# A hybrid convolution and attention network on one core: the spectral stage written out, with the next pair's transposes made inside the current one

## The chip, the cores and the metric

The kernel runs on one core of one Trainium2 chip. Five compute engines matter here: PE (TensorE: matmuls, with its weight loads shown as PEld), DVE (VectorE), ACT (ScalarE), POOL (GpSimd) and SP (SyncE, used here to start DMAs). The metric is the device time of one execution in microseconds (us), taken as the median of repeated runs.

## The reference, cut to what matters

An input of 8 images of 64 channels and 32x32 positions (1024 tokens each) passes through a non-local block, four convolution passes, a windowed attention, the spectral block, a linear attention and a block of experts, with residual additions and normalisations between them. The change concerns the spectral block alone:

```
def _compute_spectral(u, sigma, phi, Mpp, Mpm):
    U_plus, U_minus = _stu_conv(phi, u, PADDED_SL)
    s = sigma ** SIGMA_POW
    out = jnp.einsum('btkd,k,kde->bte', U_plus, s, Mpp)
    out = out + jnp.einsum('btkd,k,kde->bte', U_minus, s, Mpm)
    return out

def _compute_ar_u(Mu, u):
    sl = u.shape[1]
    out = jnp.zeros(u.shape[:2] + (Mu.shape[-1],), dtype=u.dtype)
    for i in range(Mu.shape[0]):
        ui = jnp.pad(u, ((0, 0), (i, 0), (0, 0)))[:, :sl]
        out = out + jnp.einsum('btd,de->bte', ui, Mu[i])
    return out
...
for i, frac in enumerate((1, 2, 4, 8)):
    xi = x[:, :T // frac]
    si = _stu(xi, sigma, phi, M_u[i], M_phi_plus[i], M_phi_minus[i])
    ...
```

Each image is convolved causally along its 1024 tokens with 16 filters (`U_plus` and `U_minus` differ by the sign of every other token). Each of the 16 results is then mixed across the 64 channels by a 64x64 matrix. To this comes an autoregressive part: the tokens shifted by 0, 1 and 2 places, each times a 64x64 matrix. The matrices depend on which eighth, quarter or half of the sequence a token lies in, since four scales with sequences of 1, 1/2, 1/4 and 1/8 of the length are added up.

## The kernel before, in words

The stages run one after another, each in a block of its own that all engines enter together; the spectral stage (`spectral_stage`, L1019 to L1175) lies between its own layer norm and the loading of the expert weights. The input of the stage is `m.normed`: 4 groups (`G`) of two images each, called pairs here, with 2x64 channels on 128 partitions and 1024 tokens along the free axis.

For each pair `g` the stage does the following, in a hardware loop (`Fori`) on each engine:

- POOL copies the pair's tokens in reverse order into `u` (L1062), as soon as the taps of the pair before have been issued and done (`ar_ok`).
- PE transposes `u` in eight 128x128 pieces (L1078) into the first bank of each filter accumulator `f_ps[0]` and `f_ps[1]`. ACT rounds the result to f16 (L1139), DVE subtracts to get the low f16 half (L1160); both go to `ut`, of which there is one.
- ACT copies the two images apart, to the two diagonal quarters of the zeroed tile `apart` (L1136), and PE does the three autoregressive taps on it into the output accumulator `o_ps` (L1092): three passes of 8 matmuls each with K = 128 rows and 64 output columns. The first of them waits for `o_c`, the addition of the previous pair's output to `x` by DVE (L1174); the last also waits for `ut_c`.
- An inner loop `j` of 8 turns handles two filters a turn. `filtered(j, n)` (L1107) convolves with one filter: for each of two images 18 matmuls with f16 operands, twelve with 512 columns and six with 256, into `f_ps[b]`. DVE copies the upper 64 partitions' half and ACT the other half, shifted by one token, to `sums[n]` (L1169, L1146). DVE also copies the filter's mixing table from `m.mix` to `mixk[n]` (L1167). `mixed(j, n)` (L1118) multiplies `sums[n]` by that table into `o_ps`: 8 matmuls in f32, each shown as two passes, two at a time on the two 64-column halves of the array. The order on PE in a turn is filtered, filtered, mixed, mixed.

All f32 matmuls in the trace appear twice for each call, once for each pass.

`out_of` gives the place in `o_ps` for a segment of tokens and a parity, `tokens` and `turned` the views of `ut` and of the transposed tiles, `SEGMENTS` the four stretches of tokens with weights of their own.

Behind the stage the next block starts with `expert_load` by SP, and only then the next layer norm.

Of the kernel before, what the change touches and what calls it, by code (L numbers as in the profile page):

```python
# [999 lines left out]

FILTERS = 16
# [17 lines left out]
def spectral_stage(nc, m):  # L1019

    KP = FILTERS // 2
    with ExitStack() as ctx:
        sb, pb, sem = open_pools(nc, ctx)
        u = sb("sp_u", [P, T])
        apart = sb("sp_apart", [P, 2, AR - 1 + T])
        ut = sb("sp_ut", [P, PIECES16, 2, SPANS, 2, C], F16)
        sums = [sb(f"sp_sums{k}", [P, 2, T]) for k in range(2)]
        mixk = [sb(f"sp_mix{k}", [P, SCALES, 2, C]) for k in range(2)]
        f_ps = [pb(f"sp_f{b}", [P, T]) for b in range(2)]  # L1040
        o_ps = pb("sp_o", [P, 2, 2, T // 4])
        (u_ok, apart_ok, ut_hi, ut_ok, ut_c, f_ok, f_act, f_dve, mk_ok, mix_ok, ar_ok, o_c, zero, first_ok) = (sem("st_" + n) for n in (
            "u", "apart", "ut_high", "ut", "ut_taken", "filtered", "taken_act", "taken_dve", "mix_in", "mixed", "ar_done", "added", "zeroed", "first"))
# [6 lines left out]
        def tokens(piece, i):  # L1050

            return ut[:, piece, :, 2 * i:2 * i + 2, :, :].rearrange("p b i a c -> p b (i a) c")

        def turned(i):
            return f_ps[i][:, 0:BANK].rearrange("p (i b c) -> p b i c", b=2, c=C)

        with nc.Block() as block:
            @block.gpsimd
            def _(pool):
                with pool.Fori(0, G) as g:  # L1060
                    pool.wait_ge(ar_ok, g + 1)
                    nc.gpsimd.tensor_copy(u[:, ::-1], m.normed[:, ds(g * (T // 128), T // 128), :].rearrange("p n t -> p (n t)")).then_inc(u_ok, 1)  # L1062

            @block.tensor
            def _(pe):
                pe.sem_inc(mix_ok, 2)
                pe.sem_inc(ar_ok, 1)
                pe.wait_ge(first_ok, 1)
                pe.wait_ge(m.table_in, 16 * PIECES16 * FILTERS)
                with pe.Fori(0, G) as g:  # L1070
                    pe.wait_ge(u_ok, g + 1)

                    pe.wait_ge(f_act, g * (2 * FILTERS) + 2)
                    pe.wait_ge(f_dve, g * (2 * FILTERS) + 2)
                    for i in range(SPANS):
                        for par in range(2):
                            first = SPAN * (SPANS - 1 - i) + 1 - par
                            mm = nc.tensor.transpose(f_ps[i // 2][:, (i % 2) * SPAN + par * P:(i % 2) * SPAN + (par + 1) * P],  # L1078
                                                     u[:, first:first + SPAN - 1:2], m.ident[:, :])
                        mm.then_inc(ut_ok, 1)  # L1080

                    pe.wait_ge(apart_ok, g * 2 + 2)
                    pe.wait_ge(o_c, g + 1)
                    opened = set()
                    for tap in range(AR):
                        if tap == AR - 1:
                            pe.wait_ge(ut_c, g * 2 + 2)
                        for seg, (lo, cnt) in enumerate(SEGMENTS):
                            for par in range(2):
                                first = AR - 1 - tap + lo + par  # L1090
                                bank = (lo // (T // 2), par)
                                mm = nc.tensor.matmul(out_of(lo, cnt, par), m.ar[:, SCALES - 1 - seg, tap * C:(tap + 1) * C],  # L1092
                                                      apart[:, :, first:first + cnt - 1:2], start=bank not in opened, stop=False, skip_group_check=True)
                                opened.add(bank)
                    mm.then_inc(ar_ok, 1)

                    def filtered(j, n):
                        for b in range(2):

                            pe.wait_ge(f_act, g * (2 * FILTERS) + j * 4 + (2 * n + b + 1))  # L1100
                            pe.wait_ge(f_dve, g * (2 * FILTERS) + j * 4 + (2 * n + b + 1))
                            for half in range(2):
                                spans = [i for i in range(SPANS) if i * SPAN < (half + 1) * BANK]
                                for i in spans:
                                    lo = max(half * BANK, i * SPAN)
                                    for hu, hf in PRODUCTS:
                                        mm = nc.tensor.matmul(f_ps[b][:, lo:(half + 1) * BANK], ut[:, hu, b, i, :, :].rearrange("p a c -> p (a c)"),  # L1107
                                                              m.hankel[:, hf, ds(j * 2 + n, 1), lo - i * SPAN:(half + 1) * BANK - i * SPAN].rearrange("p k t -> p (k t)"),
                                                              start=(i == 0 and (hu, hf) == PRODUCTS[0]), stop=(i == spans[-1] and (hu, hf) == PRODUCTS[-1]))
                            mm.then_inc(f_ok, 1)  # L1110

                    def mixed(j, n):
                        pe.wait_ge(mk_ok, g * FILTERS + j * 2 + (n + 1))
                        pe.wait_ge(f_act, g * (2 * FILTERS) + j * 4 + (2 * n + 2 + 2))
                        pe.wait_ge(f_dve, g * (2 * FILTERS) + j * 4 + (2 * n + 2 + 2))
                        for seg, (lo, cnt) in enumerate(SEGMENTS):
                            for par in range(2):
                                mm = nc.tensor.matmul(out_of(lo, cnt, par), mixk[n][:, SCALES - 1 - seg, par, :], sums[n][:, :, lo + par:lo + cnt:2],  # L1118
                                                      start=False, stop=False, skip_group_check=True)
                        mm.then_inc(mix_ok, 1)  # L1120

                    with pe.Fori(0, KP) as j:
                        filtered(j, 0)
                        filtered(j, 1)
                        mixed(j, 0)
                        mixed(j, 1)

            @block.scalar
            def _(act):
                act.sem_inc(f_act, 2)  # L1130
                act.wait_ge(zero, 1)
                with act.Fori(0, G) as g:
                    act.wait_ge(ar_ok, g + 1)
                    source = m.normed[:, ds(g * (T // 128), T // 128), :].rearrange("p n t -> p (n t)")
                    for b in range(2):
                        nc.scalar.copy(apart[HALF[b], b, AR - 1:], source[HALF[b], :]).then_inc(apart_ok, 1)  # L1136
                    act.wait_ge(ut_ok, g * 4 + 4)
                    for i in range(2):
                        nc.scalar.copy(tokens(0, i), turned(i)).then_inc(ut_hi, 1)  # L1139
# [809 lines left out]
```

## Time and profile before

| | us |
|---|---|
| Median of 3 runs | 1521.3 (1521.09 to 1521.32) |
| The profiled execution | 1520.63 |
| Its span, first to last instruction | 1518.9 |
| PE busy | 1362.2 (90%) |
| PE weight loads busy | 871.6 (57%) |
| DVE busy | 629.4 (41%) |
| ACT busy | 591.5 (39%) |
| POOL busy | 176.7 (12%) |
| Mean granted clock of PE | 0.953 |

The times are microseconds from the start of the span. The spectral stage reaches from 755.4 to 1339 us and is the longest of the kernel. Busy matmuls overlap each other by the way their ends are modelled, so two rows of a busy PE are compared by their starts. In the rows, "x" is a count of instructions, "mean ns" the mean of one, "idle before" the idle time of the engine ahead of it and what ended it. A granted clock of 1.00 is 2.4 GHz, 0.5 is 1.2 GHz.

### The profile page before, as it was taken

How to read it: one execution, taken by the hardware profiler on the slowest of the kernel's cores; microseconds unless marked ns; L12 is line 12 of the kernel's file. 1: busy time of each engine (PE TensorE's matmuls, PEld its weight loads, DVE VectorE, ACT ScalarE, POOL GpSimd, SP SyncE). 2: the span in 40 equal slices, each digit the busy share in tenths (PEclk: the TensorE clock that was granted, in tenths of full speed). 3: DMA queues.
4: the chain of work that ended last, by engine and by line, in shares of the span. 5: the costliest groups of instructions: out<-in, count | busy, mean ns of one | idle time of the engine just before them, and what ended most of it. 6: DMA issues, size and time to landing. Idle time of an engine off the chain costs nothing. (4 is left out here: it accounts for less than half of the span.)

```text
span 1518.9 us, 27460 instructions
## 1 busy us (share of the span) xinstructions
PE 1362.2 (90%) x10754; PEld 871.6 (57%) x10754; DVE 629.4 (41%) x942; ACT 591.5 (39%) x1029; POOL 176.7 (12%) x175
## 2 busy tenths in 40 slices
PE   8999968889886899999699999999999999948767
PEld 5223357778775777777555555555555555536444
DVE  3981131121113677777532332333332323335662
ACT  3986742225674444444522222222222222223350
POOL 4000029400003222222100000000000000003000
PEclk9979979999998899999999999999999999979978
DMA  4900000000006000000000000000000000040001
GB/s 105 112 1 1 1 3 0 0 0 0 0 0 222 2 2 2 2 2 2 1 1 0 0 0 0 0 0 0 0 0 0 0 0 0 0 112 1 0 1 56
DMA packets 34302, 23.91 MB, mean 16 GB/s; under 512 B 24653, under 2 KB 28781, under 8 KB 34237
## 3 DMA queue, kind: packets, MB, share of 16 engines
q1 hardware_dynamic: 33853, 21.92, 6.6%
q10 hardware_dynamic: 384, 1.07, 0.3%
q8 instruction: 48, 0.79, 0.2%
q14 instruction: 17, 0.14, 0.0%
HBM read 20.80 MB, written 2.18 MB: 15 GB/s over the span
## 5 line engine op out<-in xcount | busy, mean ns | idle before, releaser
L1107 PE MATMUL sp_f<-hankel,sp_ut 128*128 x2304 | 420.9, 344 | 0.0
L1107 PEld LDWEIGHTS sp_f<-hankel,sp_ut 128*128 128x128 f16 x2304 | 222.8, 98 | 216.8 <-issue 27.6
L1146 ACT COPY sp_sums<-sp_f 64x1023 f32<-64x1023 f32 x128 | 129.0, 1008 | 428.5 <-PE sp_f L1107 428.5
L1169 DVE COPY sp_sums<-sp_f 64x1024 f32<-64x1024 f32 x128 | 155.3, 1213 | 91.8 <-PE sp_f L1107 91.8
L1167 DVE COPY sp_mix<-mix 128x512 f32 x64 | 27.4, 427 | 282.5 <-PE sp_f L1107 282.5
L1118 PE MATMUL sp_o<-sp_sums,sp_mix 128*64 128x128 f32 (+2 forms) x1024 | 123.7, 392 | 0.0
L502 PE MATMUL convv<-runningv,toeplitz 128*128 128x128 f32 x610 | 86.6, 289 | 15.0 <-DVE runningv L519 14.9
L502 PEld LDWEIGHTS convv<-runningv,toeplitz 128*128 128x128 f32 x610 | 75.0, 193 | 26.6 <-DVE runningv L519 26.6
L502 PE MATMUL convh<-runningh,toeplitz 128*128 128x128 f32 x610 | 84.3, 285 | 4.3 <-DVE runningh L519 1.2
L1118 PEld LDWEIGHTS sp_o<-sp_sums,sp_mix 128*64 128x64 f32 x1024 | 63.1, 134 | 37.5 <-issue 15.5
L801 POOL TENSOR_TENSOR win_probs<-win_probs,win_inv 128x1024 f32<-128x1024 f32 x32 | 60.8, 1901 | 186.5 <-DVE win_inv L969 186.5
L502 PEld LDWEIGHTS convh<-runningh,toeplitz 128*128 128x128 f32 x610 | 74.2, 192 | 13.2 <-DVE runningh L519 13.2
L355 ACT ACTIVATE nl_spent<-nl_ps,nl_max 128x1024 bf16<-128x1024 f32 x64 | 71.3, 1115 | 9.1 <-DVE nl_max L404 9.0
L362 ACT ACTIVATE cols<-nl_ps 128x1024 f32<-128x1024 f32 x64 | 62.1, 1021 | 29.5 <-PE nl_ps L266 29.5
L404 DVE TENSOR_REDUCE nl_max<-nl_ps 128x1 f32<-128x1024 f32 x64 | 72.8, 1219 | 0.0
L840 PEld LDWEIGHTS s_ps<-pieces,queries 64*128 64x128 f32 x512 | 62.9, 196 | 14.4 <-issue 14.4
L231 PE MATMUL nl_ps<-mix 32*128 32x512 f32 x128 | 68.6, 705 | 2.8 <-ACT nl_spent L355 2.3
L233 PE MATMUL nl_ps<-nl_phi_b,nl_theta_b 32*128 32x512 f32 x128 | 68.6, 705 | 0.0
L955 DVE TENSOR_REDUCE win_max<-s_ps 128x16 f32<-128x1024 f32 x32 | 39.2, 1224 | 68.5 <-PE s_ps L840 68.5
L840 PE MATMUL s_ps<-pieces,queries 64*128 64x64 f32 x512 | 67.4, 284 | 0.0
L840 PE MATMUL s_ps<-pieces_swapped,queries 64*128 64x64 f32 x512 | 67.0, 284 | 0.0
L919 ACT ACTIVATE win_probs_t<-t_ps 128x512 f32<-128x512 f32 x32 | 19.1, 597 | 113.3 <-PE t_ps L852 113.3
(309 smaller groups left out, 1860.8 us busy)
## 6 DMA issues: line engine op xcount, KB each, us to landing
hankel<-phi_rows SPq DMA_DIRECT2D x32, 256.0 KB, 6.8
ex_w<-in_L_ffn_weight SPq DMA_DIRECT2D x1, 2080.0 KB
m_plus<-in_L_ffn_M_phi_plus SPq DMA_DIRECT2D x2, 1024.0 KB, 13.9
m_minus<-in_L_ffn_M_phi_minus SPq DMA_DIRECT2D x2, 1024.0 KB, 16.6
out<-x SPq DMA_DIRECT2D x8, 256.0 KB, 3.3
x<-in_x ACTq DMA_DIRECT2D x2, 512.0 KB, 8.0
x<-in_x SPq DMA_DIRECT2D x2, 512.0 KB, 9.2
ar<-in_L_ffn_M_u SPq DMA_DIRECT2D x2, 192.0 KB, 3.4
```

Of the source, the lines that this page charges most:

```text
L231: nc.tensor.matmul(slots(s)[j][:, 0:BANK], theta[q][rows_of(im), k * P:(k + 1) * P], phi[q][rows_of(im), 0:BANK], start=True, stop=True)
L233: nc.tensor.matmul(slots(s)[j][:, BANK:T], theta_b[far, q, k * P:(k + 1) * P], phi_b[far, q, :], start=True, stop=True).then_inc(s_ok, 1)
L355: nc.scalar.activation(spent[j][:, :], slots(s)[j][:, :], ACT.Exp, bias=nmax[:, q, k, im:im + 1], accum_out=rsum[:, q, k, im:im + 1]).then ...
L362: nc.scalar.activation(probs_t[u % 2][:, 2 * pair:2 * pair + 2, :].rearrange("p a n -> p (a n)"), ring[j % 3][:, :], ACT.Exp).then_inc(p_o ...
L404: nc.vector.tensor_reduce(nmax[:, q, k, im:im + 1], slots(s)[j][:, :], axis=AX.X, op=ALU.max, negate=True).then_inc(mx_ok, 1)
L502: mm = nc.tensor.matmul(conv[odd][:, :, :], m.toeplitz[:, wn, s, :], running[1 - odd][:, :, s:s + PAIRS], start=False, stop=(s == SHIFTS - 1))
L801: nc.gpsimd.tensor_tensor(whole, whole, rinv[:, :].to_broadcast([P, NT, KEYS]), ALU.mult).then_inc(n_ok, 1)
L840: mm = nc.tensor.matmul(s_ps[:, r, p, place(w), :], queries[HALF[r], p, w, :, :].rearrange("p h n -> p (h n)"), keys, start=False, stop=(p ...
L1107: mm = nc.tensor.matmul(f_ps[b][:, lo:(half + 1) * BANK], ut[:, hu, b, i, :, :].rearrange("p a c -> p (a c)"), m.hankel[:, hf, ds(j * 2 + ...
L1118: mm = nc.tensor.matmul(out_of(lo, cnt, par), mixk[n][:, SCALES - 1 - seg, par, :], sums[n][:, :, lo + par:lo + cnt:2], start=False, stop= ...
L1146: nc.scalar.copy(sums[n][HALF[1], b, 1:T], f_ps[b][HALF[1], 0:T - 1]).then_inc(f_act, 1)
L1169: nc.vector.tensor_copy(sums[n][HALF[0], b, :], f_ps[b][HALF[0], :]).then_inc(f_dve, 1)
```

## The change

The three hardware loops are replaced by Python loops, so that the program of each engine is straight code over 64 steps (`STEPS`: 4 pairs of 16 filters). In it:

- PE's order is `filtered(n)`, then `mixed(n - 1)`, for every step n; in step 1 of a pair `nearest(g)` comes between them, and after step 8 (`PREP_AT`) of a pair `prepare(g + 1)`, the transposes of the next pair.
- The transposes go to accumulator banks of their own (`t_ps`), and `ut` is doubled. ACT's rounding and DVE's subtraction of the next pair come ahead of their copies of step 9.
- The three taps become two passes: the tile `near` holds an image on its lower 64 partitions and the same image one token later on the upper 64, so that the first pass (K = 128, weights `near_w`) does taps 0 and 1; the second (K = 64) does tap 2 from the lower half. POOL fills `near` with four 64-partition copies for each pair and builds `near_w` with two small copies at the start, after a memset; ACT's copies and DVE's large memset of `apart` are gone.
- `mixed` reads `m.mix` in place; DVE's copies to `mixk` are gone.
- DVE adds the output of a pair after its copies of step 0 of the next pair.

```diff
+    STEPS = G * FILTERS
+    PREP_AT = FILTERS // 2
+    PAD = AR - 1
-        apart = sb("sp_apart", [P, 2, AR - 1 + T])
-        ut = sb("sp_ut", [P, PIECES16, 2, SPANS, 2, C], F16)
+        near = sb("sp_near", [P, 2, PAD + T])
+        near_w = sb("sp_near_w", [P, SCALES, C])
+        ut = [sb(f"sp_ut{k}", [P, PIECES16, 2, SPANS, 2, C], F16) for k in range(2)]
-        mixk = [sb(f"sp_mix{k}", [P, SCALES, 2, C]) for k in range(2)]
+        t_ps = pb("sp_t", [P, T])
...
+                nc.gpsimd.memset(near[:, :, 0:PAD + 1], 0.0).then_inc(zero, 1)
+                pool.wait_ge(zero, 1)
+                for half in range(2):
+                    nc.gpsimd.tensor_copy(near_w[HALF[half], :, :], m.ar[HALF[half], :, half * C:(half + 1) * C]).then_inc(zero, 1)
+                    pool.wait_ge(zero, half + 2)
+                for g in range(G):
+                    if g:
+                        pool.wait_ge(turned_ok, g)
+                    nc.gpsimd.tensor_copy(u[:, ::-1], source(g)).then_inc(u_ok, 1)
+                    pool.wait_ge(u_ok, g + 1)
+                    if g:
+                        pool.wait_ge(near_done, g)
+                    for b in range(2):
+                        for tap in range(2):
+                            nc.gpsimd.tensor_copy(near[HALF[tap], b, PAD + tap:PAD + T], source(g)[HALF[b], 0:T - tap]).then_inc(near_ok, 1)
+                            pool.wait_ge(near_ok, 4 * g + 2 * b + tap + 1)
...
+                def filtered(n):
+                    g, k = n // FILTERS, n % FILTERS
+                    if k == 0:
+                        pe.wait_ge(ut_lo, 2 * g + 2)
+                    for b in range(2):
+                        if n:
+                            pe.wait_ge(f_act, 2 * n - 1 + b)
+                            pe.wait_ge(f_dve, 2 * n - 1 + b)
...
+                    if g:
+                        pe.wait_ge(o_c, g)
                     opened = set()
+                    for seg, (lo, cnt) in enumerate(SEGMENTS):
+                        for par in range(2):
+                            bank = (lo // (T // 2), par)
+                            nc.tensor.matmul(out_of(lo, cnt, par), near_w[:, SCALES - 1 - seg, :], near[:, :, PAD + lo + par:PAD + lo + cnt:2],
+                                             start=bank not in opened, stop=False, skip_group_check=True)
+                            opened.add(bank)
+                    for seg, (lo, cnt) in enumerate(SEGMENTS):
+                        for par in range(2):
+                            mm = nc.tensor.matmul(out_of(lo, cnt, par), m.ar[HALF[0], SCALES - 1 - seg, PAD * C:AR * C], near[HALF[0], :, lo + par:lo + cnt:2],
+                                                  start=False, stop=False, skip_group_check=True)
+                    mm.then_inc(near_done, 1)
...
+                prepare(0)
+                pe.wait_ge(m.table_in, 16 * PIECES16 * FILTERS)
+                for n in range(STEPS):
+                    g, k = n // FILTERS, n % FILTERS
+                    filtered(n)
+                    if k == 1:
+                        nearest(g)
+                    if n:
+                        mixed(n - 1)
+                    if k == PREP_AT and g + 1 < G:
+                        prepare(g + 1)
+                mixed(STEPS - 1)
...
+                for n in range(STEPS):
+                    if n % FILTERS == PREP_AT + 1 and n // FILTERS + 1 < G:
+                        low(n // FILTERS + 1)
+                    for b in range(2):
+                        dve.wait_ge(f_ok, 2 * n + b + 1)
+                        if n >= 2:
+                            dve.wait_ge(mix_ok, n - 1)
+                        nc.vector.tensor_copy(sums[n % 2][HALF[0], b, :], f_ps[b][HALF[0], :]).then_inc(f_dve, 1)
+                    if n % FILTERS == 0 and n:
+                        add(n // FILTERS - 1)
+                add(G - 1)
```

## Rows read from the trace of the kernel before

**Rows 1.** The costliest groups of the page: the filters, the mixing and the two copies.
```profile
L1107 PE MATMUL sp_f<-hankel,sp_ut 128*128 x2304 | 420.9, 344 | 0.0
L1146 ACT COPY sp_sums<-sp_f 64x1023 f32<-64x1023 f32 x128 | 129.0, 1008 | 428.5 <-PE sp_f L1107 428.5
L1169 DVE COPY sp_sums<-sp_f 64x1024 f32<-64x1024 f32 x128 | 155.3, 1213 | 91.8 <-PE sp_f L1107 91.8
L1118 PE MATMUL sp_o<-sp_sums,sp_mix 128*64 128x128 f32 (+2 forms) x1024 | 123.7, 392 | 0.0
```

**Rows 2.** Busy time by stretch: window and length, five engines, granted clock, DMA share, GB/s.
```profile
755.00:766.10 11.10, 8.21 (x56) 5.08 (x56) 3.12 (x5) 3.17 (x4) 1.04 (x1) 0.85 0.01 1
766.10:901.20 135.10, 135.10 (x834) 71.47 (x832) 44.30 (x48) 34.34 (x34) 1.04 (x1) 1.00 0.00 0
901.20:911.60 10.40, 8.43 (x58) 5.33 (x56) 4.05 (x6) 1.07 (x2) 0.00 (x0) 0.84 0.00 0
...
1046.70:1055.50 8.80, 6.85 (x58) 4.39 (x56) 4.05 (x6) 1.07 (x2) 0.00 (x0) 1.00 0.00 0
...
1190.50:1200.90 10.40, 8.45 (x58) 5.07 (x56) 4.05 (x6) 1.07 (x2) 0.00 (x0) 0.84 0.00 0
1200.90:1336.00 135.10, 135.10 (x834) 71.48 (x832) 44.30 (x48) 32.27 (x32) 0.00 (x0) 1.00 0.00 0
```

**Rows 3.** Timeline between the second and third pair: start, length, engine, line, operation, count.
```profile
1046.74 1.22 PE L1078 MATMUL sp_f<-ident,sp_u 128*128 128x128 f32 x8
1046.97 2.80 DVE L1174 TENSOR_TENSOR x<-sp_o,x 64x512 f32 x4 [2.75 <-PE sp_o L1118]
...
1049.92 5.70 PE L1092 MATMUL sp_o<-sp_apart,ar 128*64 128x128 f32 x48 [1.95 <-DVE x L1174]
```

**Rows 4.** Timeline at the start of the stage, up to the first filter.
```profile
755.45 1.04 POOL L1062 COPY sp_u<-normed 128x1024 f32 x1 [24.18 <-PEq L1067]
...
757.81 1.82 PE L1078 MATMUL sp_f<-ident,sp_u 128*128 128x128 f32 x8 [3.72 <-DVE sp_sums L1153]
...
760.30 1.29 DVE L1160 TENSOR_TENSOR sp_ut<-sp_f,sp_ut 128x512 f16<-128x512 f32 x2 [2.93 <-ACT sp_ut L1139]
...
766.16 1.04 PE L1107 MATMUL sp_f<-hankel,sp_ut 128*128 x5
```

**Rows 5.** Timeline of PE alone in short windows, from filters to mixing and back.
```profile
778.61 0.60 PE L1107 MATMUL sp_f<-hankel,sp_ut 128*128 x3
779.04 0.27 PE L1107 MATMUL sp_f<-hankel,sp_ut 128*128 x1
779.25 0.33 PE L1118 MATMUL sp_o<-sp_sums,sp_mix 128*64 128x128 f32 x2
779.41 0.40 PE L1118 MATMUL sp_o<-sp_sums,sp_mix 128*64 128x128 f32 x4
780.21 0.62 PE L1118 MATMUL sp_o<-sp_sums,sp_mix 128*64 128x512 f32 x2
780.65 0.62 PE L1118 MATMUL sp_o<-sp_sums,sp_mix 128*64 128x512 f32 x2
782.47 0.62 PE L1118 MATMUL sp_o<-sp_sums,sp_mix 128*64 128x512 f32 x2
783.02 0.39 PE L1107 MATMUL sp_f<-hankel,sp_ut 128*128 x1
```

**Rows 6.** Window attention: PE from 64-row tiles to 128 rows and 64 columns.
```profile
531.70 0.27 PE L840 MATMUL s_ps<-pieces,queries 64*128 64x64 f32 x1
531.90 0.33 PE L859 MATMUL z_ps<-win_heads_t,win_vo 128*64 128x128 f32 x2
```

**Rows 7.** POOL's groups from 200 to 420 us: its nearest small copy.
```profile
L626 POOL COPY x<-rows 64x64 f32<-64x64 f32 x4 | 1.2, 288 | 56.1 <-SPq L492 56.0
```

**Rows 8.** Straight code in the window attention: busy time by stretch, and its instruction queue.
```profile
515.00:730.00 215.00, 201.18 (x3118) 167.21 (x3118) 154.79 (x232) 98.46 (x146) 55.77 (x30) 1.00 0.01 2
...
q8 instruction: 27, 0.44, 0.8%
```

More of the change, by code:

```diff
@@ L997, in _ @@
                 add(LAST)
+TILES = T // P
 FILTERS = 16
@@ L1083, in _ @@
-                    pe.wait_ge(o_c, g + 1)
-                    opened = set()
[L1085 to L1126, printed above, removed]
+                    mm.then_inc(turned_ok, 1)
+                def filtered(n):
[6 more added lines that the diff above has]
+                            pe.wait_ge(f_dve, 2 * n - 1 + b)
+                        for half in range(2):
+                            spans = [i for i in range(SPANS) if i * SPAN < (half + 1) * BANK]
+                            for i in spans:
+                                lo = max(half * BANK, i * SPAN)
+                                for hu, hf in PRODUCTS:
+                                    mm = nc.tensor.matmul(f_ps[b][:, lo:(half + 1) * BANK], ut[g % 2][:, hu, b, i, :, :].rearrange("p a c -> p (a c)"),
+                                                          m.hankel[:, hf, k, lo - i * SPAN:(half + 1) * BANK - i * SPAN],
+                                                          start=(i == 0 and (hu, hf) == PRODUCTS[0]), stop=(i == spans[-1] and (hu, hf) == PRODUCTS[-1]))
+                        mm.then_inc(f_ok, 1)
@@ new lines, in mixed @@
+                def mixed(n):
+                    k = n % FILTERS
+                    pe.wait_ge(f_act, 2 * n + 2)
+                    pe.wait_ge(f_dve, 2 * n + 2)
+                    for seg, (lo, cnt) in enumerate(SEGMENTS):
+                        for par in range(2):
+                            mm = nc.tensor.matmul(out_of(lo, cnt, par), m.mix[:, k, SCALES - 1 - seg, par, :], sums[n % 2][:, :, lo + par:lo + cnt:2],
+                                                  start=False, stop=False, skip_group_check=True)
+                    mm.then_inc(mix_ok, 1)
@@ L1179 @@
+                add(G - 1)
 HEAD_DIM = C // HEADS
-TILES = T // P
 def norm_stage(nc, m, tag):
```

94 lines of the change are left out of this document (39 added, 55 removed).

## The prediction, made before the changed kernel ran

> **What bounds the kernel now.** I read the costliest groups first [rows 1]: the filters' matmuls (L1107) and the mixing (L1118) hold PE for over 540 us, a third of the kernel. ACT and DVE, which empty the filter banks, take 1008 and 1213 ns for a half and then wait for the next filter (428.5 and 91.8 us of idle time ended by L1107). So PE is late and the others wait for it. Then the stage by stretches [rows 2]. Within a pair PE has no idle time at full clock: 135.1 us of 135.1, 834 matmuls, and the same in the last pair as in the first. Between the pairs lie stretches of 10.4, 8.8 and 10.4 us, and 11.1 us ahead of the first filter. The stage is thus four times 135.1 plus these; the filters run from 766.1 to 1336.0, which is 569.9 = 540.4 + 29.6 with rounding. After the stage every engine enters the next block together, so what PE saves here comes off the end in full.
>
> The timeline of one of the stretches [rows 3] shows what it is made of: transposes, 1.22 us; 1.95 us in which PE waits for DVE's addition (2.80 us) to clear the accumulator; three taps, 5.70 us, 1.90 a pass. In the first and third of these stretches the granted clock is 0.84, in the second 1.00 [rows 2]: after the same wait of about 2 us PE twice fell to 1.2 GHz for a while and once did not. That is the 1.6 us by which they differ.
>
> **The change part by part.**
>
> *The three stretches between pairs go:* -29.6 us (10.4 + 8.8 + 10.4) [rows 2]. The addition now runs beside the filters of step 1: DVE finishes it some 4.8 us after `mixed` of the last step starts (1.9 us of mixing and 2.8 of addition), and its next copy is due after 1.9 + 3.3 us, when the first image's half filter is done. Fits, with 0.4 us to spare, and PE asks for the cleared accumulator only after a whole further filter of 6.5 us. If DVE were late here it would push a copy that itself has over 3 us of slack, since `f_ps[0]` is wanted again only after the other image. The rounding and subtraction for the next pair (under 2.5 us together [rows 4]: the sequence from the transposes' end at 759.63 to 761.59 was 1.96) stand ahead of step 9's first copy, due 3.3 us after the transposes; they fit too. POOL's copy of `u` and its four copies for `near` (about 1 us each, by the 1.04 of [rows 4]) have 13 us in the first pair before `nearest` and over 100 us in the others. All these are hidden, and cost nothing while the cover of 3.3 us for each image stands.
>
> *What returns inside the pairs.* Transposes three times: 1.22 us each plus one further switch of tile shape, 0.1: 4.0 in all; they lose perhaps 0.15 of that to overlap with their neighbours, so 3.6 to 4.0, I take 3.8. `nearest` four times: two passes of 1.90 [rows 3] and a further switch of shape on either side of the 64-row pass, 0.1 each: 4.0 with the entry, and four times that is 15.8. The trace has no pass of this kind with K = 64 into 64 columns in this place; from below it is half (0.95, if two row halves could run together, which the code here doesn't ask for), from above a pass and a half. A switch from 64-row tiles to 128 rows and 64 columns is in the trace: 0.20 us from start to start [rows 6], where such a matmul otherwise takes 0.11. So 1.90 + 0.2 is the value I take.
>
> *The mixing is now split.* Before, two mixings stood together, 32 times; now 63 blocks each stand between two filters. The price of a change-over is in [rows 5]. From the last filter matmul (779.04) to the first mixing (779.25) are 0.21 us, while the filter matmul ahead of it (the third of the group that ends at 779.21, 0.27 long, so started at 778.94) was followed after 0.10: 0.10 lost. The first mixing pair takes 0.16 (779.25 to 779.41) where the trace's next take 0.11: 0.05. Back again: 782.47 to 783.02 is 0.55, where two such passes follow each other in 0.44 (780.21 to 780.65): 0.11. Together 0.26 for a round trip. There are 31 more of them: 31 x 0.26 = +8.1 us. This is the term that speaks against the change, and it lies on PE alone with nothing to hide it. Bounds: 0.20 (the two gaps alone) gives 6.2; 0.40 (both matmuls' full recorded tails, 0.27 and 0.62 less the steps of 0.11 and 0.44, exposed) gives 12.4.
>
> The Trainium skill, TensorEngine Tiling (Array Packing), section Key Properties, says that changing the tiling mode, as against the tile, drains the TensorE. The rows agree in kind, and put 0.1 us on a side. By that rule alone each of the 31 new round trips is a loss, whatever the loops save; it is the base of the slower rival below.
>
> *The table read in place, the register work of the loops:* nothing. DVE's copy to `mixk` (0.43 us) lay in DVE's idle time, and PE shows no idle time in a pair [rows 2], so address arithmetic and branches were hidden in full. From below zero too: no row has PE waiting for them.
>
> *The start of the stage.* Before, the first filter starts at 766.16, behind the taps; `ut` was ready at 760.30 + 1.29 = 761.59 [rows 4]. POOL now has a memset and two small copies ahead of `u`. A 64x64 copy takes 0.29 [rows 7], one of 1024 elements 1.04 [rows 4]; 256 elements thus about 0.44, so the prelude is 0.15 to 0.3 + 2 x 0.44 + three waits of about 0.06, some 1.3 us. `u` is then ready at 757.8 instead of 756.5. PE waited until 757.81 for DVE's memsets anyway, so the transposes start about then, 0 to 0.3 later. First filter at 761.6 to 762.0: -4.3 us. But PE now idles about 2 us between transposes and filters, just after an idle time of 3.7. After the waits of 2 us between pairs the clock fell two times in three; I take it that it does here: +1.6 (the difference of the stretches above). Net -2.7; without the fall -4.3.
>
> *The sum:* -29.6 + 3.8 + 15.8 + 8.1 - 2.7 = -4.6 us. Against the profiled execution, 1520.63, that is 1516.0; its span is 1518.9, with 1.7 around it that stays. The median of the runs is 1521.3, 0.7 above the profiled one. Against it I get 1516.7, and with the clock staying up 1515.1. I put down 1516.
>
> **The rivals.** What a measurement of this kernel can tell from no change is about 0.2%, 3.0 us.
>
> *Slower: the switches cost more when each mixing stands alone.* Two mixings back to back may have hidden part of the change-over, and what a single one costs can't be seen in a trace that has none. If a round trip of the new kind costs more than 0.26, all 63 pay it: the saving of 4.6 is gone at 0.26 + 4.6/63 = 0.33, and the kernel is slower by 3 us from 0.38. At 0.45 it gives 63 x 0.19 = 12 more: 1528. Against it: the gaps within [rows 5] are seen at both ends of a block that was as full as before, and the window attention pays the same 0.2 from start to start in blocks of 16 [rows 6]. Chance 0.07.
>
> *Straight code must be fetched.* The loop's body stayed in the engine; now PE alone runs some 2 x 3500 instructions once each. If each delivery of code held PE up by 0.3 us, the gain would be gone, at 28 or so deliveries (7000 instructions by 256, an estimate from 27 deliveries for the window attention's 2 x 3118 on PE and a few hundred elsewhere [rows 8]): 1524 at 0.3, more beyond. Against it: that attention ran twice as many matmuls per us (3118 in 215 us) as the filters do (834 in 135), in straight code, at 201 us busy of 215. Chance 0.06.
>
> *No change to be measured.* The same terms with the prelude of POOL longer, `nearest` at 4.5 and a round trip at 0.32: -4.6 + 0.5 + 2 + 2 = about 0, 1521. In smaller part the same happens where the clock falls differently in later stages, which start at another moment: each fall is worth 1.6. Chance 0.2.
>
> *More gained:* the clock doesn't fall, the round trip is 0.20 and the short pass overlaps its neighbours: -4.6 - 1.6 - 2 - 2 = -10, 1511. Chance 0.17. *That the change doesn't do what it says*, that is, PE still waits at the pair's end because the addition or the rounding comes late: 2 us three times, 1522; it falls in the two cases above.
>
> **How the numbers follow.** The forecast, 1516, has a chance of 0.50. With the gain of over 3.0 us from it and from "more" (0.50 + 0.17, and a little of the third case): faster 0.70; of the two slower rivals (0.13) about a third would stay within 3.0 us: same 0.21, slower 0.09. The range goes from 1511.5 (more gained) to 1520.5 (nearly no change); it leaves out the slower ones and half of the third case.
>
> **What would show it.** Right: within a pair the mean step (one filter of 36 matmuls, one mixing of 16) is 8.56 us (135.1/16 = 8.44, and half of 0.26 more); no idle time of PE at the pairs' ends; the first filter at about 762; `nearest` 3.9 us; the last mixing ends 4 to 6 us earlier relative to the stage's start. Wrong: a step of over 8.65 (the switches), irregular gaps of PE ended by "issue" (code), waits ended by the addition, the subtraction or POOL's `near`, or a stage start behind 763.

## The result and the profile after

The changed kernel takes 1512.5 us (median of 9 runs, 1509.5 to 1517.4) where the kernel before takes 1521.1 (median of the 9 runs beside them). The ratio is 0.9952, with a 95% interval of 0.9936 to 0.9967: 7.3 us less, give or take 2.4. It goes by the means, 1512.9 and 1520.2, and leaves out one of the nine runs before the change, which took 2987.3 us; so it is smaller than the 8.6 between the medians. A second series of the same two kernels gave 0.9959 (0.9940 to 0.9979). The forecast was 1516, which is 5.3 below the 1521.3 that it started from, with a range of 1511.5 to 1520.5.

The profiled execution has a span of 1511.9 us against 1518.9. Its page:

```profile
PE 1360.8 (90%) x10690; PEld 858.5 (57%) x10690; DVE 605.9 (40%) x877; ACT 582.3 (39%) x1021; POOL 194.2 (13%) x194
...
L1098 PE MATMUL sp_f<-hankel,sp_ut 128*128 128x512 f16 (+1 forms) x2304 | 429.1, 345 | 2.1 <-DVE sp_ut L1170 2.1
...
L1190 DVE COPY sp_sums<-sp_f 64x1024 f32<-64x1024 f32 x128 | 155.8, 1217 | 388.8 <-PE sp_f L1098 388.8
...
L1129 PE MATMUL sp_o<-sp_sums,mix 128*64 128x128 f32 (+2 forms) x1024 | 129.5, 393 | 0.0
```

The filters (now L1098) and the mixing (L1129) are the groups of [rows 1]. Idle time of PE before the filters is 2.1 us in all, and it belongs to the very first of them. DVE has lost its copies of the table and waits for PE all the longer, 388.8 us.

Only the spectral stage was changed, so the stage is what is to be compared. I take it from the end of ACT's last copy of the norm stage (L690) to the start of DVE's last additions. First the kernel before, then the one after, the timelines of ACT and DVE there:

```profile
754.12 0.59 ACT L690 COPY normed<-backs 128x512 f32<-128x512 f32 x1 [0.25 <-PE backs L674]
...
1336.20 2.80 DVE L1174 TENSOR_TENSOR x<-sp_o,x 64x512 f32 x4 [2.70 <-PE sp_o L1118]
```
```profile
752.09 0.58 ACT L690 COPY normed<-backs 128x512 f32<-128x512 f32 x1 [0.58 <-PE backs L674]
...
1328.24 2.80 DVE L1177 TENSOR_TENSOR x<-sp_o,x 64x512 f32<-64x512 f32 x4 [2.56 <-PE sp_o L1129]
```

Before: 1336.20 - 754.71 = 581.5 us. After: 1328.24 - 752.67 = 575.6. The stage is 5.9 us shorter. The other 1.1 of the 7.0 in the span is from stages that nobody touched: the norm ends 2.0 earlier, and what follows the addition takes 1.0 longer. Among the traces of this study, all with the same code ahead of the stage, the end of that norm lies anywhere from 750.4 to 756.5 us. The stage lengths below are therefore the sharper measure. They are of one trace each; the timed ratios say whether a difference is there in other runs too.

Inside the stage, a place with the transposes of the next pair (timeline of PE and its neighbours, after):

```profile
838.89 2.03 PE L1129 MATMUL sp_o<-sp_sums,mix 128*64 128x128 f32 x16
...
840.84 1.23 PE L1081 MATMUL sp_t<-ident,sp_u 128*128 128x128 f32 x8
...
841.91 6.65 PE L1098 MATMUL sp_f<-hankel,sp_ut 128*128 128x512 f16 x36
842.11 1.07 ACT L1153 CAST sp_ut<-sp_t 128x512 f16<-128x512 f32 x2 [2.11 <-PE sp_t L1081]
...
842.73 1.29 DVE L1170 TENSOR_TENSOR sp_ut<-sp_t,sp_ut 128x512 f16<-128x512 f32 x2 [2.51 <-ACT sp_ut L1153]
845.35 1.01 ACT L1163 COPY sp_sums<-sp_f 64x1023 f32<-64x1023 f32 x1 [2.17 <-PE sp_f L1098]
...
848.49 2.03 PE L1129 MATMUL sp_o<-sp_sums,mix 128*64 128x128 f32 x16
```

Rounding and subtraction are over at 844.02, and the next copies are due at 845.35: they fit with 1.3 us to spare. From the start of one step to that of the next are 848.49 - 838.89 = 9.60 us here, and 8.55 in a step without transposes, so these cost 1.05. The first `nearest`:

```profile
775.05 2.04 PE L1114 MATMUL sp_o<-sp_near,sp_near_w 128*64 128x128 f32 x16
...
777.02 2.05 PE L1119 MATMUL sp_o<-sp_near,ar 64*64 64x128 f32 x16
...
779.00 2.03 PE L1129 MATMUL sp_o<-sp_sums,mix 128*64 128x128 f32 x16
```

Two passes, 1.97 and 1.98 us. And the start of the stage, as timeline and as busy time by stretch (columns as in [rows 2]):

```profile
752.94 0.10 POOL L1054 MEMSET sp_near<- 128x6 f32 x1 [22.59 <-POOLq L654]
...
754.02 1.04 POOL L1062 COPY sp_u<-normed 128x1024 f32<-128x1024 f32 x1
...
755.11 1.98 PE L1081 MATMUL sp_t<-ident,sp_u 128*128 128x128 f32 x8 [3.06 <-POOL sp_u L1062]
...
759.18 15.94 PE L1098 MATMUL sp_f<-hankel,sp_ut 128*128 128x512 f16 x72 [2.09 <-DVE sp_ut L1170]
```
```profile
745.00:751.20 6.20, 4.48 (x35) 3.63 (x34) 5.83 (x14) 4.50 (x12) 0.00 (x0) 1.00 0.00 0
751.20:752.70 1.50, 0.85 (x4) 0.45 (x3) 0.00 (x0) 0.89 (x2) 0.00 (x0) 0.51 0.00 0
752.70:759.20 6.50, 2.00 (x9) 1.63 (x10) 1.38 (x4) 1.07 (x2) 5.83 (x8) 0.50 0.00 0
759.20:764.90 5.70, 5.70 (x16) 2.15 (x17) 0.00 (x0) 0.00 (x0) 1.28 (x2) 0.50 0.01 3
764.90:770.00 5.10, 5.10 (x31) 2.93 (x30) 2.43 (x2) 2.01 (x2) 0.00 (x0) 1.00 0.00 0
```

PE ran at 1.2 GHz from 751.2 to 764.9, and 5.7 us of that lie under the filters: 16 matmuls there, then 31 in the next 5.1. The clock fell while PE was still at the last transposes of the norm stage, 1.4 us before that stage ended and ahead of the idle times of 3.06 and 2.09 us. So neither the stage's new code nor its idle time brought on the fall. The kernel before, in its trace, came out of the norm at 2.4 GHz and was low for a shorter time and later:

```profile
745.00:758.10 13.10, 7.65 (x60) 6.46 (x59) 10.01 (x21) 7.93 (x18) 1.04 (x1) 1.00 0.00 0
758.10:761.50 3.40, 3.32 (x22) 2.52 (x22) 1.20 (x2) 2.60 (x4) 0.00 (x0) 0.50 0.02 5
```

The traces of this study thus enter the stage in two ways, and stage lengths are best compared within one. With the clock already low, 1.4 to 1.9 us before the norm's end and for 13.7 us in all, come both traces of the changed kernel and those of twos, late transposes, three passes, table copied and fours. With the clock still up at the norm's end come the kernel before, its loops written out, PE kept busy and reversal first. The last two kernels of the table below came with it low as well, but only for 6.8 us.

### The profile page after: what moved, and what is told of

It reads as the page before. It is cut to its first block and busy times, and to the rows that moved or that the text cites. A ratio compares the mean times of both kernels' runs of the same rounds, so it can differ in the third digit from the quotient of the medians.

```text
span 1511.9 us, 26170 instructions
## 1 busy us (share of the span) xinstructions
PE 1360.8 (90%) x10690; PEld 858.5 (57%) x10690; DVE 605.9 (40%) x877; ACT 582.3 (39%) x1021; POOL 194.2 (13%) x194
## 3 DMA queue, kind: packets, MB, share of 16 engines
q10 hardware_dynamic: 384, 1.07, 0.3%
## 5 line engine op out<-in xcount | busy, mean ns | idle before, releaser
L1098 PE MATMUL sp_f<-hankel,sp_ut 128*128 128x512 f16 (+1 forms) x2304 | 429.1, 345 | 2.1 <-DVE sp_ut L1170 2.1
L1098 PEld LDWEIGHTS sp_f<-hankel,sp_ut 128*128 128x128 f16 x2304 | 221.2, 98 | 243.6 <-ACT sp_sums L1163 44.4
L1190 DVE COPY sp_sums<-sp_f 64x1024 f32<-64x1024 f32 x128 | 155.8, 1217 | 388.8 <-PE sp_f L1098 388.8
L1129 PE MATMUL sp_o<-sp_sums,mix 128*64 128x128 f32 (+2 forms) x1024 | 129.5, 393 | 0.0
L1129 PEld LDWEIGHTS sp_o<-sp_sums,mix 128*64 128x64 f32 x1024 | 60.1, 134 | 27.2 <-issue 16.2
L840 PEld LDWEIGHTS s_ps<-pieces_swapped,queries 64*128 64x128 f32 x512 | 62.5, 196 | 0.0
## 6 DMA issues: line engine op xcount, KB each, us to landing
m_plus<-in_L_ffn_M_phi_plus SPq DMA_DIRECT2D x2, 1024.0 KB, 13.7
```

Of the source, the lines that this page charges most:

```text
L840: mm = nc.tensor.matmul(s_ps[:, r, p, place(w), :], queries[HALF[r], p, w, :, :].rearrange("p h n -> p (h n)"), keys, start=False, stop=(p ...
L1098: mm = nc.tensor.matmul(f_ps[b][:, lo:(half + 1) * BANK], ut[g % 2][:, hu, b, i, :, :].rearrange("p a c -> p (a c)"), m.hankel[:, hf, k, l ...
L1129: mm = nc.tensor.matmul(out_of(lo, cnt, par), m.mix[:, k, SCALES - 1 - seg, par, :], sums[n % 2][:, :, lo + par:lo + cnt:2], start=False, ...
L1190: nc.vector.tensor_copy(sums[n % 2][HALF[0], b, :], f_ps[b][HALF[0], :]).then_inc(f_dve, 1)
```

## The experiments

The theory: PE bounds the stage, and the gain is the balance of five terms: the wait at the pairs' ends (with the falls of the clock behind it), a pass of the taps, the start of the stage, the low clock there, and against them a fixed price for every change between filters and mixing. The rivals: the loops' going is what pays; the copy of the table matters; the change-over is a wait for ACT's or DVE's copy.

All kernels are the changed one with one edit, unless it says otherwise. "Stage" is measured as above, "ratio" is to the kernel before in the same series.

| kernel | stage, us | against after | ratio (95% interval) |
|---|---|---|---|
| before | 581.5 | +5.9 | 1 |
| after | 575.6, again 575.4 | 0 | 0.9952, again 0.9959 |
| mixings in twos | 567.5 | -8.1 | 0.9924 (0.9904 to 0.9944) |
| transposes late | 585.2 | +9.7 | 1.0026 (1.0011 to 1.0041) |
| three 64-row passes | 582.1 | +6.6 | 1.0005 (0.9991 to 1.0018) |
| table copied | 575.3 | -0.2 | 0.9968 (0.9946 to 0.9990) |
| PE kept busy | 572.0 | -3.6 | 0.9961 (0.9940 to 0.9982) |
| reversal first | 573.6 | -2.0 | one run only, 1509.4 us |
| mixings in fours | 563.3 | -12.3 | 0.9883 (0.9845 to 0.9922) |
| loops of before written out | 579.3 | +3.8 | 0.9992 (0.9977 to 1.0007) |
| all three: fours, busy, reversal first | 561.0 | -14.6 | 0.9872 (0.9845 to 0.9899) |
| the same, with the load beside | 560.8 | -14.8 | 0.9762 (0.9731 to 0.9793) |

**Mixings in twos.**

```diff
-                    if n:
-                        mixed(n - 1)
+                    if n % 2:
+                        mixed(n - 1)
+                        mixed(n)
...
-                mixed(STEPS - 1)
```

> The changed kernel with one thing undone: the mixings stand in twos again (filter, filter, mixing, mixing), all else stays. Theory (each change-over between filter and mixing costs PE a fixed 0.22 to 0.26 us for the round trip): 31 to 32 round trips fewer, a pair of filters takes 16.88 instead of 17.11 us, and the stage is 7 to 8 us shorter than in the changed kernel; about 1505, ratio to the kernel before 0.990. Rival (the change-over is a wait for ACT's or DVE's copy, which the order filter, mixing hides and the order in twos exposes): the pair of filters stays at 17.1 or gets longer, ratio 0.995 or above.

```profile
782.90 13.15 PE L1098 MATMUL sp_f<-hankel,sp_ut 128*128 128x512 f16 x72
...
799.76 1.58 PE L1098 MATMUL sp_f<-hankel,sp_ut 128*128 128x512 f16 x8
```

Two filters and two mixings take 799.76 - 782.90 = 16.86 us, as before the change, against 2 x 8.554 = 17.11 in it. The difference of 0.25 is the price of one round trip. 31 of them are 7.8, and the transposes, which now stand between two filters, take 0.96 instead of 1.07 three times; together 8.1, and the stage is 8.1 shorter. The order in twos made it faster, so the change-over is no wait that the single order would hide.

Is it the change of tile shape that costs, or the change from f16 to f32 operands, which comes with it? The same trace has a filter followed by the transposes, which are f32 too but keep the 128*128 shape:

```profile
833.48 6.66 PE L1098 MATMUL sp_f<-hankel,sp_ut 128*128 128x512 f16 x36
839.98 1.12 PE L1081 MATMUL sp_t<-ident,sp_u 128*128 128x128 f32 x8
840.93 6.65 PE L1098 MATMUL sp_f<-hankel,sp_ut 128*128 128x512 f16 x36
847.51 0.68 PE L1129 MATMUL sp_o<-sp_sums,mix 128*64 128x128 f32 x8
```

From the start of a filter to the transposes are 6.50 us, as between the starts of two filters, and from the start of one to the mixing 6.58. And in the changed kernel a mixing takes 1.96 from start to start, whether the f16 filter or the f32 transposes follow. So the time is lost with the shape, and not with the number format.

**Mixings in fours**, with four sum tiles, `nearest` in step 3 of a pair, and the waits on `mix_ok` moved by two:

```diff
-        sums = [sb(f"sp_sums{k}", [P, 2, T]) for k in range(2)]
+        sums = [sb(f"sp_sums{k}", [P, 2, T]) for k in range(4)]
...
-                    if n:
-                        mixed(n - 1)
+                    if n % 4 == 3:
+                        for done in range(n - 3, n + 1):
+                            mixed(done)
...
```

> The changed kernel with the mixings in fours (four filters, four mixings), which takes four sum tiles in place of two. Theory (fixed cost of 0.22 us for each round trip between filter and mixing): 48 round trips fewer than in the changed kernel, 10.7 us shorter in the stage, and 3.6 us shorter than with mixings in twos; four filters and four mixings take 33.5 us. Rival (at the fourth mixing PE waits for the copy of the filter just done, or something else gives out): no better than in twos.

```profile
797.22 26.14 PE L1098 MATMUL sp_f<-hankel,sp_ut 128*128 128x512 f16 x144
...
830.69 4.61 PE L1098 MATMUL sp_f<-hankel,sp_ut 128*128 128x512 f16 x25
```

33.47 us for four filters and four mixings, where four steps of the changed kernel take 34.22. That is 0.75 for three round trips, 0.25 each again. My 10.7 had been worked out with 0.22 and 48 round trips. There are 47 fewer (63 blocks of mixings become 16), 11.8 us at 0.25; the transposes between two filters give 0.3, and the low clock cost 0.2 less in this trace: 12.3, as measured. Three orders on the same line: the price is fixed, per round trip, and additive.

**Transposes late**: the next pair's transposes go ahead of the last filter's mixing, as near the pair's end as the order allows.

```diff
-                    if k == PREP_AT and g + 1 < G:
+                    if k == FILTERS - 1 and g + 1 < G:
```

ACT's and DVE's halves of it move to the first step of the next pair.

> The changed kernel with the transposes of the next pair made ahead of the last mixing of a pair instead of after step 8, so that the first filter of the next pair waits for the rounding and the subtraction. Theory (what the early transposes save is the wait for ACT and DVE, 2 us three times, and the fall of PE's clock behind it): 6 us longer than the changed kernel with the clock up, up to 11 with a fall after each wait. Of the wait the last mixing may hide nothing, as it stands ahead of the transposes in time in half. Rival (the saving comes from the taps and the addition alone): within 1 us of the changed kernel.

```profile
899.76 1.23 PE L1081 MATMUL sp_t<-ident,sp_u 128*128 128x128 f32 x8
902.99 3.59 PE L1098 MATMUL sp_f<-hankel,sp_ut 128*128 128x512 f16 x11 [2.00 <-DVE sp_ut L1170]
```
```profile
903.20:907.00 3.80, 3.80 (x13) 1.62 (x12) 0.00 (x0) 0.00 (x0) 0.00 (x0) 0.56 0.02 4
...
1194.00:1198.00 4.00, 4.00 (x14) 1.71 (x13) 0.12 (x1) 0.13 (x1) 0.00 (x0) 0.60 0.01 4
```

PE waits 2.0 us for the subtraction at each of three pairs' ends, 902.99 - 899.76 = 3.23 from the start of the transposes to the filter instead of 1.07: 6.5 us together. At two of the three ends the granted clock then fell (0.56 and 0.60 in these stretches), 1.7 each. 6.5 + 3.4 = 9.9, and 9.7 were measured. This one edit undoes the whole gain and more: the kernel is slower than the one before.

**Three 64-row passes** for the taps instead of one pass of 128 rows and one of 64:

```diff
+                    for tap in range(AR):
+                        for seg, (lo, cnt) in enumerate(SEGMENTS):
+                            for par in range(2):
+                                bank, first = (lo // (T // 2), par), PAD - tap + lo + par
+                                mm = nc.tensor.matmul(out_of(lo, cnt, par), m.ar[HALF[0], SCALES - 1 - seg, tap * C:(tap + 1) * C], near[HALF[0], :, first:first + cnt - 1:2],
...
```

> The changed kernel with the taps as three passes of K = 64 rows, each from the lower half of the tile, in place of one pass of 128 rows and one of 64. Theory (a pass costs PE 1.9 us whatever its rows, and POOL's building of the tile is hidden): 4 x 1.9 = 7.6 us, less one change of tile shape four times (0.4), so 7.2 longer than the changed kernel. Rival (a pass of 64 rows is cheaper than one of 128): 2 to 5 us longer.

```profile
776.10 5.71 PE L1115 MATMUL sp_o<-sp_near,ar 64*64 64x128 f32 x48
781.75 2.03 PE L1126 MATMUL sp_o<-sp_sums,mix 128*64 128x128 f32 x16
```

5.65 us for three passes of 64 rows; in [rows 3] three passes of 128 rows took 5.62 (1049.92 to the filter at 1055.54). The rows don't matter, the passes do: 5.65 - 3.95 = 1.70, four times 6.8, and 6.6 were measured (7.2 were expected, with 1.9 for a pass). Taps 0 and 1 in one pass are worth as much as the whole gain, so that this kernel stands at 1.0005.

**Table copied**: DVE's copies of the mixing table put back.

```diff
+                        if b == 0:
+                            nc.vector.tensor_copy(mixk[n % 2][:, :, :, :].rearrange("p s a e -> p (s a e)"),
+                                                  m.mix[:, n % FILTERS, :, :, :].rearrange("p s a e -> p (s a e)")).then_inc(mk_ok, 1)
...
```

The mixing reads the copy and waits for it.

> The changed kernel with DVE's copy of each filter's mixing table put back (0.43 us, 64 times), the mixing reading the copy. Theory (the copy lies in DVE's idle time, and the mixing that reads it comes a whole filter later): the step stays at 8.55 us, no difference to the changed kernel. Rival (reading the large table in place is what makes or costs time): the step changes by over 0.03 us, 2 us or more in all.

The step is 8.55 us, and the stage 575.3:

```profile
786.74 2.03 PE L1131 MATMUL sp_o<-sp_sums,sp_mix 128*64 128x128 f32 x16
...
795.29 2.03 PE L1131 MATMUL sp_o<-sp_sums,sp_mix 128*64 128x128 f32 x16
```

Nothing gained or lost by reading in place.

**The loops of before written out.** The kernel before, its seven hardware loops of the stage (one on POOL, two each on PE, ACT and DVE) as Python loops:

```diff
-                with pe.Fori(0, G) as g:
+                for g in range(G):
...
-                    with pe.Fori(0, KP) as j:
+                    for j in range(KP):
...
```

> The kernel before with its hardware loops written out as straight code and nothing else changed. Theory (the loops' address arithmetic and branches were hidden behind PE's work, and code arrives in time): the same time as before within 1 us, two filters and two mixings still 16.86 to 16.92 us. Rival (part of the gain is the loops' going): 2 to 4 us faster. Second rival (straight code holds PE up): slower, with gaps of PE that nothing else ends.

Two filters and two mixings still take 16.85 us:

```profile
775.13 3.83 PE L1118 MATMUL sp_o<-sp_sums,sp_mix 128*64 128x128 f32 x32
...
791.98 3.91 PE L1118 MATMUL sp_o<-sp_sums,sp_mix 128*64 128x128 f32 x32
```

From 775.13 to 791.98 are 16.85. The ratio of 0.9992 can't be told from 1. Its stage is 2.2 us shorter than that of before. Of this 1.9 lie in the stretches between the pairs, where the clock fell once and not twice (some 1.6) and PE waited a little less, and 0.2 in the stage's entry; within the pairs there is no difference. Unrolling is how the new order was written down, and pays and costs nothing that can be told here.

**PE kept busy** at the start of the stage, by identity matmuls into a bank that the first filter overwrites:

```diff
+                def warm(count):
+                    for _ in range(count):
+                        nc.tensor.matmul(f_ps[0][:, 0:P], m.ident[:, :], m.ident[:, :], start=True, stop=True)
+
+                warm(5)
                 prepare(0)
+                warm(8)
```

> The changed kernel with PE given work for nothing at the start of the stage: five identity matmuls ahead of the first transposes and eight between these and the first filter, into a bank that the filter overwrites. Theory (the low clock of 5.7 us into the first filters comes from PE's idle time ahead of them, 3.1 and 2.1 us): the clock is up when the filters start, the first two filters take 13.1 instead of 15.9 us and the transposes up to 0.9 less, so 2.8 to 3.7 us in all. Rival (the clock there follows from the norm stage before, or the added work delays the first filter): 0 to 1 us, or a first filter that starts later by as much as it gains.

```profile
751.42 1.35 PE L1135 MATMUL sp_f<-ident 128*128 128x128 f32 x10 [0.93 <-PEq L654]
753.56 1.23 PE L1081 MATMUL sp_t<-ident,sp_u 128*128 128x128 f32 x8 [0.78 <-POOL sp_u L1062]
...
756.87 13.14 PE L1098 MATMUL sp_f<-hankel,sp_ut 128*128 128x512 f16 x72 [0.30 <-DVE sp_ut L1176]
```
```profile
750.50:760.00 9.50, 7.49 (x51) 5.71 (x52) 1.38 (x4) 1.66 (x3) 7.11 (x9) 1.00 0.01 2
```

The clock stayed at 1.00, two filters took 13.07 instead of 15.87 us, and the stage 3.6 us less. Not all of this is the useless work's: this trace left the norm stage with the clock up, where that of the changed kernel left it with the clock down. The fair partner is the next experiment, which also left it with the clock up, has no useless work, and took 15.70 us for its two filters. The difference is 2.6 us, between one trace and one. In the timed runs (0.9961) nothing stands out from the changed kernel.

**Reversal first**: POOL's first copy to `u` ahead of its memset and of the copies to `near_w`.

```diff
+                nc.gpsimd.tensor_copy(u[:, ::-1], source(0)).then_inc(u_ok, 1)
                 nc.gpsimd.memset(near[:, :, 0:PAD + 1], 0.0).then_inc(zero, 1)
...
-                    nc.gpsimd.tensor_copy(u[:, ::-1], source(g)).then_inc(u_ok, 1)
+                        nc.gpsimd.tensor_copy(u[:, ::-1], source(g)).then_inc(u_ok, 1)
```

In the loop over the pairs the copy moves under `if g:`, so that it isn't made twice for the first.

> The changed kernel with POOL's first reversed copy ahead of its memset and the two copies for the near weights. Theory (PE's first transposes wait for POOL's prelude of 1.08 us): the transposes and the first filter start 1.0 us earlier after the end of the norm stage. Rival (something else of the stage's entry holds PE as long): under 0.3 us.

```profile
745.00:753.60 8.60, 4.30 (x30) 3.09 (x28) 4.08 (x11) 4.20 (x10) 2.71 (x5) 1.00 0.00 0
753.70:760.40 6.70, 5.29 (x15) 2.05 (x16) 1.26 (x2) 0.43 (x1) 4.24 (x5) 0.50 0.01 2
```

The transposes start at 751.80, 1.37 us after the norm's end (750.43) instead of 2.44. That is the 1.1 of the prelude. The stage is 2.0 shorter; the remaining 0.9 is the clock, which in this trace fell only at 753.65: the transposes took 1.22 us instead of 1.98, the first two filters 15.70 instead of 15.87. Without the head start of 1.1, a changed kernel that enters the stage with the clock up, as the kernel before did in its trace, would thus have a stage of some 574.6 us, 6.9 less than before and not 5.9. That is an estimate from one trace.

**All three**: fours, busy, reversal first.

> Mixings in fours, PE kept busy at the start of the stage, POOL's reversed copy first, together. Theory (the three are independent, 12.3, 3.6 and 1.1 to 2.0 us in the stage as seen apart, the last two sharing the part of the low clock): 16 to 17 us shorter in the stage than the changed kernel, about 1497, ratio to the kernel before 0.985. Rival (they overlap): no better than in fours alone.

The stage is 561.0, only 2.3 below fours alone. Here the useless matmuls ran at the low clock themselves and stood in the way:

```profile
753.49 2.47 PE L1136 MATMUL sp_f<-ident 128*128 128x128 f32 x10 [0.93 <-PEq L654]
755.76 1.92 PE L1082 MATMUL sp_t<-ident,sp_u 128*128 128x128 f32 x8
...
759.99 25.36 PE L1099 MATMUL sp_f<-hankel,sp_ut 128*128 128x512 f16 x139
```
```profile
752.20:759.00 6.80, 5.87 (x29) 5.54 (x27) 0.82 (x6) 1.69 (x4) 5.16 (x8) 0.50 0.01 2
```

Five calls take 2.27 us instead of the 1.1 of the experiment above, so that the transposes start at 2.6 us after the norm's end and the first filter at 6.8, where fours alone has it at 6.5. What is gained is the clock under the filters, 2.6: it had fallen 1.0 us before the norm's end, at 752.2, and was back at 759.0, after 6.8 us and ahead of the first filter. The last kernel below shows the same, again 6.8 us; the seven traces that fell in this way without useless work were low for 13.7. This is the better evidence that the work shortens the low clock. The forecast of 16 to 17 missed by 2: the head start of POOL was spent. In the timed runs (0.9872 against 0.9883) it can't be told from fours alone.

**The same, with the load beside.** In the trace of the changed kernel PE is idle for 19.5 us after the stage, while SP issues the loads of the expert weights in a block of its own. The last kernel puts that into the block of the next norm:

```diff
-                with nc.Block() as block:
+                def load(block, out_ok, n):
                     @block.sync
                     def _(sp):
                         expert_load(nc, m, ins, sp)
-                norm_stage(nc, m, "l")
+                norm_stage(nc, m, "l", load)
```

> The kernel with all three, and with SP's loads of the expert weights issued beside the next layer norm instead of in a block of their own ahead of it. Theory (PE is idle for 19 to 20 us after the stage, of which SP's issuing takes 15): 15 us shorter than with all three, about 1482. Rival (the norm is then slowed, or its block waits for SP in turn): under 8 us.

```profile
1317.27 2.80 DVE L1184 TENSOR_TENSOR x<-sp_o,x 64x512 f32<-64x512 f32 x4 [6.19 <-PE sp_o L1130]
...
1320.39 5.44 PE L661 MATMUL centredl<-centre,x 128*128 128x128 f32 x32 [3.17 <-PEq L1051]
1320.99 14.58 SPq L1601 DMA_DIRECT2D ex_w<-in_L_ffn_weight  x2
```

The norm starts 3.1 us after the last addition began, with SP's 14.6 us beside it. The kernel takes 1484.2 us, ratio 0.9762, and is the fastest of the study. 16 us of that come from this one edit, which has nothing to do with the change.

## Why the prediction was right, point by point

| term | forecast, us | measured, us |
|---|---|---|
| stretches between pairs go | -29.6 | -29.6 |
| transposes, three times | +3.8 | +3.2 |
| `nearest`, four times | +15.8 | +15.8 |
| 31 more round trips | +8.1 | +6.8 |
| first filter earlier | -4.3 | -4.9 |
| low clock under the first filters | +1.6 | +2.8 |
| sum | -4.6 | -5.9, as in the stage |

The first row is read from the trace before; in the trace after nothing stands in the place of these stretches. The fourth is what is left of the time from the first filter to the last addition once the other terms are taken off: 569.1 - 15.8 - 3.2 - 2.8 = 547.3 us after, 570.0 - 29.6 = 540.4 before.

- *PE is the bound, and what it saves comes off the end:* right. The filters wait for nobody but once, for 2.1 us at the start.
- *The stretches between the pairs go and nothing takes their place:* right; the late transposes show what stood behind it, the 2 us of waiting and the fall of the clock at two ends of three, just as before the change.
- *The step:* forecast 8.56 us (its own terms, 8.44 + 0.13, give 8.57), measured 8.55 in 59 of them. The price of a round trip, 0.26 from the gaps of [rows 5], is 0.25 by three orders. It came to 6.8 and not 8.1 in the sum, by the price (0.3 of it) and mainly because a pair of mixings before took 3.80 us in the mean, 3.76 to 3.85, where the changed kernel with mixings in twos shows 3.77 to 3.78 throughout. The few hundredths are there with the loops written out too (3.77 and 3.85), so they aren't the loops'; what they are wasn't tested. The Trainium skill's sentence that a change of tiling mode drains the TensorE (TensorEngine Tiling (Array Packing), Key Properties) agrees with these rows. The rows put 0.10 us on either side and 0.05 on the first pair behind it, and the filter followed by transposes of its own shape shows no such loss. The added round trips cost half of what could have been gained, but don't turn the result.
- *`nearest`:* 3.95 us against 4.0. The pass of 64 rows, whose price I had bounded by 0.95 and 2.85, costs what one of 128 rows does.
- *Transposes:* over-sized by 0.2 each, since I took the whole busy time, tail and all, where between neighbours only the distance of starts counts.
- *Start of the stage:* prelude of POOL 1.08 us against 1.3, first filter 6.5 us after the norm's end against 11.45. The mechanism was right, the gap narrower than forecast: POOL began 0.27 us after the norm's end, where the forecast had carried over the 0.74 of the kernel before, and its prelude was 0.2 shorter.
- *The clock:* the term was there, but not as forecast, neither in its size nor in its cause. I had priced it at one fall as between pairs, behind the new wait of 2 us between transposes and filters. It lasted from 751.2 to 764.9 us, cost 2.8 under the filters and 0.8 under the transposes (which is in the row of the first filter), and had begun inside the norm stage, before either wait. The kernel before lost only 3.4 us to half clock in its first 11.1 (0.85 in [rows 2]), after an idle time of 3.7 us ahead of its transposes. Why the traces leave the norm stage in two states, and what decides the length, is open.
- *The loops, the table:* nothing, as forecast, and shown by an experiment each. The rival of the fetched code did not come true. Its deliveries did, 75 in the trace after against 48 before (queue q8, instruction, of the pages), 27 more where it had reckoned with 28; but straight code of before's order, with the same 75, takes 0.9992 of its time (0.9977 to 1.0007).
- *The range* held 1512.5, which lies near its lower end. Of the 3.5 us between it and the forecast 1.3 are terms of the stage; the rest lies within the spread of the runs and of the untouched stages, and I don't explain it. Part of the agreement is luck: the round trips were put 1.3 too high and the low clock 1.2 too low, and the two cancel.

## What to carry to other kernels

Before mixing two kinds of matmul into each other's gaps, count the changes of tile shape: here each round trip cost 0.25 us with nothing to hide it, and doing two or four of a kind together gave back 8 and 12 us, more than the change itself. A phase at the head of a loop (load, transpose, split) is worth moving into the body of the turn before even if PE then does the same work, as it saves the wait and the fall of the clock that came behind it at two ends of three. When stage lengths are compared, look first whether both traces enter the stage at the same clock: that alone was worth 1 us here. And a stage's own length, read between two fixed rows of the trace, tells edits of 2 us apart where whole runs of one kernel spread over 8.

## What the runs showed of the hardware that was not expected

- A matmul pass over 64 rows and one over 128 take the same: three passes 5.65 and 5.62 us.
- A change of tile shape between matmuls costs some 0.1 us on a side, a change of the number format alone nothing: 6.50 us from a filter's start to f32 transposes of the same shape, 6.58 to the f32 mixing of another.
- PE was continuously busy for 5.7 us at a granted clock of 0.5 (759.2 to 764.9 in the trace after). The clock had fallen at 751.2, inside the norm stage, and stayed low through the idle time behind it. Useless work there went with a low clock of 6.8 instead of 13.7 us in two kernels, but ran at the low clock itself and, in the trace of all three, delayed the first filter by 0.3 us.
